# Storing an expert's tile outputs in sorted order and gathering them back during the second attention, with the second expert matrix read where it lies

## Chip, cores and metric

One NeuronCore of a Trainium2 chip runs the whole program. The metric is device time in microseconds (us) of one execution; lower is better. An execution's profile has the engines PE (TensorE; its weight loads are listed as PEld), DVE (VectorE), ACT (ScalarE), POOL (GpSimd) and SP (SyncE), and the DMA engines that serve SP's and POOL's queues.

## What is computed

`x` is 16 batches of 256 tokens of 128 numbers, in float32. Four steps follow each other; each normalizes its input and its output over the 128 numbers and adds the result to `x`:

1. an attention of 16 heads;
2. a layer of 8 experts: a router picks one expert for each token, and that expert computes `relu(x W1 + b1) W2 + b2`, which is scaled by the token's gate;
3. a causal attention of 16 heads;
4. a feed-forward with two experts and a shared part.

```
x = x + ln(attn0(ln(x)))
x = x + ln(sum_e gate_e * (relu(ln(x) @ W1[e] + b1[e]) @ W2[e] + b2[e]))
x = x + ln(causal_attn(ln(x)))
x = x + ln(routed2(ln(x)) + shared(ln(x)))
```

## The kernel before, in words

Every engine has an instruction stream of its own, written out by hand; the engines wait for one another on counting semaphores. There is no planner: the order on an engine is the order of the calls.

**Routed stage** (step 2, `routed` on each engine). The 4096 tokens are counted by expert and given *slots*, so that 128 consecutive slots hold tokens of one expert: 39 sorted tiles (`SLOT_TILES`). Two index tables are made on DVE (`sort`, L1303): `token` (which token a slot holds) and `owner` (to which row of the result a slot goes). A sorted tile passes through these steps:

- SP, `load` (L669): it reads the tile's expert number from SBUF into a register (`value_load`, L671), waits until the output of the tile four before it has been made, and copies that expert's whole pack (W1, W2, b1, b2: 1156 words for each of 128 partitions, 578 KB) from `pack` into one of four ring places of `tile_pack` (L673).
- POOL, `gather` (L848): an indirect DMA brings the tile's 128 rows of 512 bytes from `routed_x` in DRAM to `s_x`, also a ring of four.
- PE: `tile_transpose` (L1696), `tile_hidden` (four products with W1 from the ring, L1704) and `tile_out` (four products with W2 from the ring, L1713), staggered by `run_tiles` (L538) so that tile s+2 is transposed, s+1 meets W1 and s meets W2 in one turn. ACT and DVE take out the hidden halves (L1054, L1382), DVE adds b2 and writes `s_y` (`tile_out`, L1385 to L1389), a ring of four.
- POOL, `give_back` (L855): an indirect DMA scatters the 128 rows of `s_y` to `routed_y` in DRAM, in token order, by `owner` (L859).

On POOL `gather` of tile s+4 and `give_back` of tile s-1 take turns (L874 to L880).

**Return.** When all the scatters have landed, SP loads the results in token order with eight plain DMAs of 512 tokens (a *block*, four tiles; L690) into `results`, and then the weights of the last step. DVE waits for a block in `route_post_stats` (L1125); `route_post_moments`, POOL's `route_post`, DVE's `route_post_norm` and POOL's `route_add` (L763) normalize it and add it to `x`.

**Second attention** (`attention(att[1])`, `run_attention` L561). An *iteration* has 12 *slots*; each engine goes through them in its own order, and one batch is attended to in an iteration, while the batches after it are prepared. Iterations run from -4; those from 2 to 9 are a hardware loop. Block 0 is normalized at iteration -4 (`neighbours`), blocks 1, 2 and 3 at -3, -1 and 1 (`RESULTS_IN`, L485), blocks 4 to 7 at the odd iterations of the loop, 3, 5, 7 and 9. DVE does a block's work between its row maxima: `RESULT_SLOTS` (L1147) puts the statistics in slot 2, the moments in slot 3 and the normalization in slot 6. PE may be ahead of DVE's row maxima by the two banks that the scores alternate between. POOL's calls in one iteration (L823) are `split_low`, `route_post`, `split_max`, `route_add`, `pre_norm` and, last, `post_norm`. At the start of this attention PE passes its time with products of ones, `keep_warm` (L1494): 64 after the last routed tile and 32 an iteration later (L1756).

Of the kernel before, what the change touches and what calls it, by code (L numbers as in the profile page):

```python
# [11 lines left out]
P = 128  # L12
D = 128
# [33 lines left out]
W1_AT, W2_AT, B1_AT, B2_AT = 0, FF, FF + FC * D, FF + FC * D + FC  # L47
PACK = B2_AT + D
# [55 lines left out]
class RoutedSignals:  # L104


    def __init__(self, sem):
# [41 lines left out]
        self.w_in = [sem(f"r_w_in{i}") for i in range(PACK_RING)]  # L149
        self.returned = [sem(f"r_returned{i}") for i in range(PACK_RING)]  # L150
# [127 lines left out]
def sandwich_kernel(nc, x_in, w_qkv0, w_o, b_o, r_w, r_b, fw1, fb1, fw2, fb2, w_qkv1, b_qkv1,  # L278
                    gate_w, ew1, eb1, ew2, eb2, sw1, sb1, sw2, sb2, out):
    with ExitStack() as ctx:  # L280
# [83 lines left out]
        places_i = y[:].rearrange("p a t d -> p (a t d)")[:, D:D + SLOT_TILES].bitcast(mybir.dt.int32)  # L364
        numbers_i = y[:].rearrange("p a t d -> p (a t d)")[:, 2 * D:2 * D + 2 * TILES].bitcast(mybir.dt.int32)\
            .rearrange("p (s t) -> p s t", s=2)
        places = sb("places", [P, SLOT_TILES])
# [19 lines left out]
        owner = sb("owner", [P, SLOT_TILES], mybir.dt.uint32)  # L387
# [20 lines left out]
        unowned = carve(sorting, SLOT_TILES)  # L408
# [30 lines left out]
        results = carve(routed_results, TILES, D)  # L439
# [18 lines left out]
        routed_y = nc.dram_tensor("routed_y", [(TILES + SLOT_TILES) * P, D], FP32, kind="Internal").ap()  # L458
# [26 lines left out]
        RESULTS_IN = {-3: (1, 1), -1: (2, 0), 1: (3, 1)}  # L485

# [74 lines left out]
        def run_attention(eng, a, iteration, before=lambda i: None):  # L561
# [3 lines left out]
            for i in range(-4, 2):  # L565
                before(i)
                iteration(*attention_schedule(a, i, i), i, RESULTS_IN.get(i) if a.causal else None)
# [12 lines left out]
        def _(sp):  # L580
# [16 lines left out]
            def load_expert(e):  # L597

                one = bass.ds(e, 1)
                sp.dma_start(pack[:, one, W1_AT:W2_AT].rearrange("p e w -> p (e w)"),  # L600
                             fw1[one].rearrange("e d f -> d (e f)")).then_inc(weights_r, 16)
                sp.dma_start(pack[:, one, W2_AT:B1_AT].rearrange("p e (c d) -> p (e c) d", c=FC),
                             fw2[one].rearrange("e (c p) d -> p (e c) d", p=P)).then_inc(weights_r, 16)

            def load_router():

                sp.dma_start(pack[:, :, B2_AT:PACK], fb2.unsqueeze(0).to_broadcast([P, EXPERTS, D])).then_inc(weights_r, 16)
# [13 lines left out]
            def attention(a):  # L621
# [28 lines left out]
                def iteration(prepare, project, find_max, fold_max, attend, finish, i=None, result=None):  # L650
# [18 lines left out]
            def load(s):  # L669
# [18 lines left out]
            for ring in range(PACK_RING):  # L688
# [1144 lines left out]
```

## Time and profile before

| | us |
|---|---|
| median of 3 runs | 936.3 (936.15 to 937.85) |
| the profiled execution | 935.09 |
| its span, first to last instruction | 933.3 |
| mean granted clock of TensorE | 0.960 of full speed |

All rows below are from that one execution; times in them count from its first instruction. A row of a *timeline* is: start, duration (us), engine, line of the kernel, operation, output<-input, how many instructions were merged into the row, and in brackets how long the engine had been idle and what ended that. In a *window* row each engine has its busy time and, in brackets, its instructions, and the last three columns are TensorE's granted clock (1.00 is 2.4 GHz, 0.50 is 1.2 GHz), the busy share of the DMA engines and GB/s. "To landing" is the time from the issue of a DMA until its last byte has been reported.

### The profile page before, as it was taken

How to read it: one execution, taken by the hardware profiler on the slowest of the kernel's cores; microseconds unless marked ns; L12 is line 12 of the kernel's file. 1: busy time of each engine (PE TensorE's matmuls, PEld its weight loads, DVE VectorE, ACT ScalarE, POOL GpSimd, SP SyncE). 2: the span in 40 equal slices, each digit the busy share in tenths (PEclk: the TensorE clock that was granted, in tenths of full speed). 3: DMA queues.
4: the chain of work that ended last, by engine and by line, in shares of the span. 5: the costliest groups of instructions: out<-in, count | busy, mean ns of one | idle time of the engine just before them, and what ended most of it. 6: DMA issues, size and time to landing. Idle time of an engine off the chain costs nothing.

```text
span 933.3 us, 22099 instructions
## 1 busy us (share of the span) xinstructions
PE 855.1 (92%) x7299; PEld 593.4 (64%) x7299; DVE 535.9 (57%) x1590; ACT 473.7 (51%) x959; POOL 449.8 (48%) x650
## 2 busy tenths in 40 slices
PE   5799999999988879888878999999999899999995
PEld 2366666666646448777445767666776577777774
DVE  2778787878896364333256786877676513332221
ACT  2177777777756214333013666666665644444442
POOL 6335555546323227777345465655552524444440
PEclk8599999999999989999987999999999999999998
DMA  4554545453312027776643434233332000000000
GB/s 110 142 143 128 148 112 153 119 149 104 108 32 66 13 112 283 290 284 232 180 134 90 121 87 122 87 112 94 108 101 54 3 1 12 12 11 11 11 12 22
DMA packets 70474, 95.97 MB, mean 103 GB/s; under 512 B 7683, under 2 KB 58147, under 8 KB 65795
## 3 DMA queue, kind: packets, MB, share of 16 engines
q1 hardware_dynamic: 67907, 89.94, 32.6%
q0 software_dynamic: 2496, 5.12, 2.0%
q8 instruction: 40, 0.66, 0.3%
q14 instruction: 31, 0.25, 0.1%
HBM read 51.74 MB, written 19.33 MB: 76 GB/s over the span
## 4 chain that ended last, share of the span: by engine, by line
PE 57%; DVE 12%; DMA 10%; POOL 9%; issue 8%; ACT 2%; SPq 1%; DVEq 0%; POOLq 0%; ACTq 0%
PE banks L1604 9%; PE banks L1790 8%; PE banks L1569 8%; PE banks L1781 8%; PE banks L1589 7%; DMA q_stack<-mT 4%; DVE nmax L1172 4%; DMA q_stack<-qk_dram 3%; PE banks L1546 3%; POOL routed_y L859 3%; PE banks L1586 3%; POOL work L852 2%; PE banks L1566 2%; PE banks L1614 2%; DMA work<-routed_x,token 2%
## 5 line engine op out<-in xcount | busy, mean ns | idle before, releaser
L1172 DVE TENSOR_REDUCE nmax<-banks 128x2 f32<-128x512 f32 (+1 forms) x448 | 298.4, 685 | 123.3 <-PE banks L1569 119.2
L982 ACT ACTIVATE stage<-banks 128x512 f32<-128x512 f32 x448 | 260.4, 600 | 121.4 <-PE banks L1589 117.7
L1569 PE MATMUL banks<-k_stack,q_stack 72*128 72x256 bf16 (+1 forms) x1024 | 180.4, 270 | 14.6 <-DMA q_stack<-qk_dram 6.6
L1589 PE MATMUL banks<-q_stack,k_stack 75*128 75x256 bf16 (+1 forms) x1024 | 172.5, 261 | 4.3 <-DMA q_stack<-mT 2.4
L1569 PEld LDWEIGHTS banks<-k_stack,q_stack 72*128 72x128 bf16 x1024 | 91.2, 100 | 55.0 <-DVE nmax L1172 25.3
L1604 PE MATMUL banks<-stage,v 128*32 128x256 f32 (+1 forms) x2048 | 124.3, 360 | 1.4 <-ACT stage L982 1.4
L1790 PEld LDWEIGHTS banks<-late 128*128 128x128 f32 x768 | 98.9, 192 | 38.2 <-issue 38.2
L1589 PEld LDWEIGHTS banks<-q_stack,k_stack 75*128 75x128 bf16 x1024 | 89.3, 98 | 49.5 <-issue 23.6
L1079 ACT ACTIVATE late<-banks,late 128x512 f32<-128x512 f32 x96 | 66.0, 687 | 82.7 <-PE banks L1781 82.7
L786 POOL TENSOR_TENSOR work<-work 128x512 f32<-128x512 f32 x32 | 37.1, 1159 | 138.2 <-ACT work L965 138.2
L1790 PE MATMUL banks<-late 128*128 128x128 f32 x768 | 99.8, 275 | 0.0
L1781 PE MATMUL banks<-late 128*128 128x512 f32 x192 | 95.6, 593 | 0.0
L1604 PEld LDWEIGHTS banks<-stage,v 128*32 128x32 f32 x2048 | 53.6, 109 | 47.6 <-issue 15.6
L1566 PE MATMUL banks<-mask_q,ident_bf 128*128 128x256 bf16 (+1 forms) x192 | 61.5, 320 | 8.8 <-DVE nmax L1172 6.3
L1586 PE MATMUL banks<-mask_k,ident_bf 128*128 128x256 bf16 (+1 forms) x192 | 60.5, 315 | 2.7 <-DMA q_stack<-mT 1.5
L989 ACT ACTIVATE work<-banks 128x512 f32<-128x512 f32 x64 | 38.2, 598 | 48.4 <-PE banks L1604 48.3
L1496 PE MATMUL banks<-ones_bf 128*128 128x512 bf16 x225 | 57.3, 419 | 2.6 <-POOL ids_i L727 2.2
L1435 DVE TENSOR_TENSOR late<-banks,late 128x512 f32<-128x512 f32 x8 | 5.5, 692 | 88.4 <-PE banks L1790 88.4
L1382 DVE TENSOR_SCALAR work<-banks,late 128x128 f32<-128x128 f32 x78 | 23.8, 348 | 54.0 <-PE banks L1704 54.0
L852 POOL DMA_INDIRECT work<-routed_x,token x39 | 37.9, 972 | 33.7 <-DVE owner L1372 22.1
L903 POOL TENSOR_TENSOR late<-late,neg_half 128x4 f32<-128x4 f32 x8 | 8.1, 1018 | 85.9 <-DVE late L1445 85.9
L812 POOL TENSOR_TENSOR post_rstd<-post_ve,neg_half 128x2 f32<-128x2 f32 x32 | 22.6, 708 | 54.3 <-DVE post_nmean L1220 54.3
(200 smaller groups left out, 1299.3 us busy)
## 6 DMA issues: line engine op xcount, KB each, us to landing
late<-late SPq DMA_DIRECT2D x39, 578.0 KB, 3.4
k_stack<-qk_dram SPq DMA_DIRECT2D x32, 576.0 KB
q_stack<-qk_dram SPq DMA_DIRECT2D x96, 192.0 KB
qk_dram<-work SPq DMA_DIRECT2D x64, 192.0 KB, 2.3
late<-L_ffn_W SPq DMA_DIRECT2D x16, 256.0 KB, 6.6
late<-routed_y SPq DMA_DIRECT2D x8, 256.0 KB, 4.4
out<-x SPq DMA_DIRECT2D x7, 256.0 KB, 2.3
x<-L_attn_x SPq DMA_DIRECT2D x3, 512.0 KB, 8.4
```

The source lines that it names most:

```text
L852: pool.indirect_dma_start(s_x[:, ring, :], None, routed_x, bass.IndirectOffsetOnAxis(token[:, s:s + 1], 0))\
L982: act.activation(probs[:, m % RING, j:j + heads, q0:SEQ], ps_st[:, a.bank(b, u, T_BANKS), 0:heads * (SEQ - q0)].rearrange("p (h q) -> p h ...
L1079: act.activation(f_h[:, u % 4, :], hidden_bank(u), ACT.Relu, bias=mb1[:, u // FC, u % FC:u % FC + 1])\
L1172: dve.tensor_reduce(nmax[:, b.pair, qt, h:h + heads], ps_s[:, a.bank(b, u, S_BANKS), :].rearrange("p (h k) -> p h k", h=heads), AX.X, ALU.max,
L1496: pe.matmul(banks[:, 3, :].rearrange("p (n d) -> p n d", d=P), ones_bf[:], wide_ones, start=True, stop=True)
L1566: pe.matmul(bank[:, :, keys - P:keys], ident_bf[:], mask_q[:].unsqueeze(1).to_broadcast([P, heads, P]), start=True, stop=False, skip_group ...
L1569: last = pe.matmul(bank[:, h, :], q_stack[0:STACK, b.ring, h0 + h, qt * P:(qt + 1) * P], k_stack[0:STACK, b.ring, h0 + h, 0:keys], start=n ...
L1586: pe.matmul(bank[:, :, 0:P], ident_bf[:], mask_k[:].unsqueeze(1).to_broadcast([P, heads, P]), start=True, stop=False, skip_group_check=True)
L1589: last = pe.matmul(bank[:, h, :], k_stack[0:SHIFT + PARTS, b.ring, h0 + h, kt * P:(kt + 1) * P], q_stack[0:SHIFT + PARTS, b.ring, h0 + h, ...
L1604: last = pe.matmul(ps_o[VW * j:VW * (j + 1), quarter % 2, q0:SEQ], v[:, b.ring, kt, quarter * HPQ + j, :], probs[:, m % RING, j, q0:SEQ], ...
L1781: pe.matmul(hidden_bank(u), mw1[:, m, c * P:(c + 1) * P], f_xT[:, pair, m, :], start=True, stop=True)\
L1790: last = pe.matmul(y_bank(pair)[:, t, :], f_h[:, u % 4, t * P:(t + 1) * P], mw2[:, m, c, :], start=u == 0 and t == 0, stop=u == UNITS - 1, ...
```

## The change

- `tile_out` no longer needs a scatter: SP stores `s_y` plainly, in sorted order, to `sorted_y` in DRAM (`keep`), right behind the `load` of the same loop step. `owner`, `places` and POOL's `give_back` go. All 39 gathers of POOL follow one another.
- A table `slot_of` (the slot of each token) takes the place of `owner`. POOL brings the results back with indirect DMAs, four for each block (`take_back`): blocks 0 and 1 at the end of the routed stage, blocks 2 and 3 at the end of POOL's iterations -2 and 0, blocks 4 to 7 at the end of its even iterations 2, 4, 6 and 8. In the loop it first copies the block's four columns of `slot_of` to `slot_now`. `back` holds two blocks.
- DVE's wait in slot 2 of the next iteration is now for these four gathers.
- The pack is laid out anew, with W2 last; SP's `load` copies W1, b1 and b2 alone (644 words). PE reads the expert's number itself (`value_load`) in each `tile_out` and takes W2 from `pack` where it lies.

```diff
-W1_AT, W2_AT, B1_AT, B2_AT = 0, FF, FF + FC * D, FF + FC * D + FC
-PACK = B2_AT + D
+W1_AT, B1_AT, B2_AT, W2_AT = 0, FF, FF + FC, FF + FC + D
+PACK = W2_AT + FC * D
...
-        results = carve(routed_results, TILES, D)
+        back = carve(routed_results, 2, TPK, D)
...
         RESULTS_IN = {-3: (1, 1), -1: (2, 0), 1: (3, 1)}
+        RETURNS = {-2: (2, 0), 0: (3, 1)}
...
                 for j in range(RING):
                     results_of = (turn * (RING // 2) + (4 + j // 2), j // 2) if a.causal and j % 2 else None
-                    iteration(*attention_schedule(a, turn * RING + (2 + j), 2 + j), None, results_of)
+                    returns_of = (turn * (RING // 2) + (4 + j // 2), j // 2) if a.causal and j % 2 == 0 else None
+                    iteration(*attention_schedule(a, turn * RING + (2 + j), 2 + j), None, results_of, returns_of)
...
-                sp.dma_start(tile_pack[:, s.ring, :], pack[:, bass.ds(e, 1), :].rearrange("p e w -> p (e w)"))\
+                sp.dma_start(tile_pack[:, s.ring, 0:W2_AT], pack[:, bass.ds(e, 1), 0:W2_AT].rearrange("p e w -> p (e w)"))\
                     .then_inc(rt.w_in[s.ring], 16)
+            def keep(s, n):
+                sp.dma_start(sorted_y[bass.ds(n * P, P), :], s_y[:, s.ring, :]).then_inc(rt.returned[s.ring], 16)
...
                 for j in range(PACK_RING):
-                    load(sorted_tile(turn, j, PACK_RING))
+                    s = sorted_tile(turn, j, PACK_RING)
+                    load(s)
+                    keep(s, turn * PACK_RING + j)
...
-            for k in range(BLOCKS):
-                sp.dma_start(results[:, k * TPK:(k + 1) * TPK, :],
-                             routed_y[k * BLOCK:(k + 1) * BLOCK, :].rearrange("(t p) d -> p t d", p=P))\
-                    .then_inc(rt.loaded[k] if k < 4 else rt.loaded_rest, 16)
...
                     if finish:
                         post_norm(finish)
+                    if returned is not None:
+                        take_back(*returned)
...
+            def take_back(k, pair):
+                if isinstance(k, int):
+                    slots = slot_of[:, k * TPK:(k + 1) * TPK]
+                else:
+                    slots = slot_now[:]
+                    pool.tensor_copy(slots, slot_of[:, bass.ds(k * TPK, TPK)]).then_inc(rt.slots_copied, 1)
+                    wait_alone(pool, rt.slots_copied, k - 3, consts)
+                for t in range(TPK):
+                    pool.indirect_dma_start(back[:, pair, t, :], None, sorted_y,
+                                            bass.IndirectOffsetOnAxis(slots[:, t:t + 1], 0))\
+                        .then_inc(rt.loaded[k] if isinstance(k, int) else rt.loaded_rest, 16)
...
-                pool.wait_ge(rt.owners, 2)
-                for s in range(PACK_RING):
-                    gather(s)
-                for s in range(SLOT_TILES + 1):
-                    if s + PACK_RING < SLOT_TILES:
-                        gather(s + PACK_RING)
-                    if s >= 1:
-                        give_back(s - 1)
+                pool.wait_ge(rt.owners, 1)
+                for s in range(SLOT_TILES):
+                    gather(s)
+                pool.wait_ge(rt.owners, 2)
+                for ring in range(PACK_RING):
+                    pool.wait_ge(rt.returned[ring], 16 * len(range(ring, SLOT_TILES, PACK_RING)))
+                take_back(0, 0)
+                take_back(1, 1)
...
             def route_post_stats(k, pair):
                 if isinstance(k, int):
-                    dve.wait_ge(rt.loaded[k], 16)
+                    dve.wait_ge(rt.loaded[k], 16 * TPK)
                 else:
-                    dve.wait_ge(rt.loaded_rest, 16 * (BLOCKS - 4))
+                    wait_alone(dve, rt.loaded_rest, 16 * TPK * (k - 3), consts)
...
+                e = pe.value_load(expert[0:1, bass.ds(s.n, 1)], min_val=0, max_val=EXPERTS - 1)
                 for c in range(FC):
-                    last = pe.matmul(tile_bank(s.pair), s_h[:, s.pair, c, :], tile_pack[:, s.ring, W2_AT + c * D:W2_AT + (c + 1) * D],
-                                     start=c == 0, stop=c == FC - 1)
+                    w2 = pack[:, bass.ds(e, 1), W2_AT + c * D:W2_AT + (c + 1) * D].rearrange("p e w -> p (e w)")
+                    last = pe.matmul(tile_bank(s.pair), s_h[:, s.pair, c, :], w2, start=c == 0, stop=c == FC - 1)
```

Left out of this diff are the new names in the argument lists, the changed offsets of b1 and b2, the smaller tables, and the waits on constants, whose count falls with `places`.

## Rows read from the trace of the kernel before

**Rows 1.** Windows: routed stage, start of the second attention, its steady part.

```profile
351.22:444.74 93.52, 81.09 (x636) 73.85 (x635) 33.97 (x113) 33.30 (x110) 69.22 (x71) 1.00 0.75 272
480.00:500.00 20.00, 15.84 (x84) 9.95 (x83) 14.86 (x40) 3.58 (x8) 10.11 (x16) 0.67 0.47 135
520.00:640.00 120.00, 116.08 (x1315) 83.28 (x1314) 91.72 (x280) 73.93 (x142) 73.80 (x118) 1.00 0.35 99
```

**Rows 2.** Timeline of the routed stage: outputs, PE's turns, POOL's two DMAs.

```profile
351.22 0.29 DVE L1388 TENSOR_TENSOR stage<-banks,late 128x128 f32<-128x128 f32 x1 [0.28 <-PE banks L1713]
351.26 0.97 PEld L1704 LDWEIGHTS banks<-work,late 128*128 128x128 f32 x8 [0.16 <-issue]
353.15 0.97 PEld L1704 LDWEIGHTS banks<-work,late 128*128 128x128 f32 x8
...
396.77 0.97 POOL L852 DMA_INDIRECT work<-routed_x,token  x1 [0.30 <-issue]
398.04 0.99 POOL L859 DMA_INDIRECT routed_y<-stage,owner  x1 [0.31 <-issue]
...
441.37 0.97 PEld L1704 LDWEIGHTS banks<-work,late 128*128 128x128 f32 x8
444.45 0.29 DVE L1388 TENSOR_TENSOR stage<-banks,late 128x128 f32<-128x128 f32 x1 [0.70 <-PE banks L1713]
```

**Rows 3.** SP's instructions by line: duration in ns, minimum/median/maximum; L671, L673, L615.

```profile
L671 SPq TENSOR_LOAD <-expert x39: 263/291/577, 332.8 to 434.3; - x39
...
DMA to landing us min/median/max: 3.2/3.4/4.4
...
L615 SPq DMA_DIRECT2D routed_x<-xn x4: 360/362/365, 272.7 to 297.0; - x4
...
DMA to landing us min/median/max: 2.3/2.3/2.4
```

**Rows 4.** Timeline of SP: the first four loads, which wait for no output.

```profile
333.75 4.88 SPq L673 DMA_DIRECT2D late<-late  x4
```

**Rows 5.** Timeline of the return and of the products of ones.

```profile
444.80 13.99 PE L1496 MATMUL banks<-ones_bf 128*128 128x512 bf16 x64 [0.39 <-DVE stage L1388]
451.39 0.87 DVE L1109 BATCH_NORM_STATS2 r_st<-late 128x6 f32<-128x128 f32 x4 [6.65 <-DMA late<-routed_y]
453.14 1.04 POOL L757 TENSOR_TENSOR r_rstd<-r_ve,neg_half 128x4 f32<-128x4 f32 x1 [6.87 <-DVE r_nmean L1123]
464.12 9.54 PE L1496 MATMUL banks<-ones_bf 128*128 128x512 bf16 x32
```

**Rows 6.** Timeline of POOL: one of the gathers that follow one another.

```profile
346.43 0.94 POOL L852 DMA_INDIRECT work<-routed_x,token  x1 [0.31 <-issue]
```

**Rows 7.** The 39 gathers of L852, from issue to landing.

```profile
DMA to landing us min/median/max: 2.6/3.3/4.1
```

**Rows 8.** Timeline of the second attention around three blocks' statistics.

```profile
481.83 0.61 POOL L779 TENSOR_TENSOR xn<-xn,rstd 128x256 f32<-128x256 f32 x1
487.21 0.86 DVE L1109 BATCH_NORM_STATS2 r_st<-late 128x6 f32<-128x128 f32 x4
...
511.49 0.61 POOL L779 TENSOR_TENSOR xn<-xn,rstd 128x256 f32<-128x256 f32 x1
519.05 0.86 DVE L1109 BATCH_NORM_STATS2 r_st<-late 128x6 f32<-128x128 f32 x4
...
578.02 0.72 POOL L821 TENSOR_TENSOR x<-x,o 128x256 f32 x1 [0.26 <-POOL o L817]
582.46 0.86 DVE L1109 BATCH_NORM_STATS2 r_st<-late 128x6 f32 x4
583.24 0.67 DVE L1172 TENSOR_REDUCE nmax<-banks 128x2 f32<-128x512 f32 x1
584.75 0.28 PE L1566 MATMUL banks<-mask_q,ident_bf 128*128 128x256 bf16 x1
```

**Rows 9.** The chain of work that ended last, 540 to 660 us: start, us, what.

```profile
582.66 0.36 DVE r_st L1109 x2
```

More of the change, by code:

```diff
@@ L566, in run_attention @@
                 before(i)
[L567 removed]
+                iteration(*attention_schedule(a, i, i), i, RESULTS_IN.get(i) if a.causal else None,
+                          RETURNS.get(i) if a.causal else None)
             turns = (BATCHES - 5) // RING
@@ L648, in stack, with iteration @@
                         sp.dma_start(q_stack[rows, b.ring, :, :], parts[0].rearrange("c i n -> i c n")).then_inc(sig.stacked, 16)
-                def iteration(prepare, project, find_max, fold_max, attend, finish, i=None, result=None):
+                def iteration(prepare, project, find_max, fold_max, attend, finish, i=None, result=None, returned=None):
                     if i == BATCHES - 2 and not a.causal:
@@ L821, in post_norm, with iteration @@
                     pool.tensor_tensor(xs, xs, t[:, q], ALU.add).then_inc(sig.x_out, 1)
-                def iteration(prepare, project, find_max, fold_max, attend, finish, i=None, result=None):
+                def iteration(prepare, project, find_max, fold_max, attend, finish, i=None, result=None, returned=None):
                     routes = {} if a.causal else {13: ((), (0, 1)), 14: ((2,), (3, 4)), 15: ((5, 6), ())}
@@ L994, in onT_out, with iteration @@
                     act.activation(onT[:], ps_shared[a.shared["on"]][:, 0:SEQ], ACT.Copy).then_inc(sig.onT_sb, 1)
-                def iteration(prepare, project, find_max, fold_max, attend, finish, i=None, result=None):
+                def iteration(prepare, project, find_max, fold_max, attend, finish, i=None, result=None, returned=None):
                     for slot in range(a.slots):
@@ L1127, in route_post_stats @@
                 if isinstance(k, int):
-                    dve.wait_ge(rt.loaded[k], 16)
+                    dve.wait_ge(rt.loaded[k], 16 * TPK)
                 else:
-                    dve.wait_ge(rt.loaded_rest, 16 * (BLOCKS - 4))
-                block_stats(k, pair, results, rt.post_stats)
+                    wait_alone(dve, rt.loaded_rest, 16 * TPK * (k - 3), consts)
+                for t in range(TPK):
+                    dve.bn_stats(r_st6[:, pair, t, :], back[:, pair, t, :]).then_inc(rt.post_stats, 1)
             def route_post_moments(k, pair):
@@ L1142, in route_post_norm @@
                     tile = bass.ds(k * TPK + t, 1)
-                    rows = results[:, tile, :].rearrange("p a d -> p (a d)")
+                    rows = back[:, pair, t, :]
                     dve.tensor_scalar(rows, rows, r_nmean[:, tile], r_rstd[:, tile], ALU.add, ALU.mult).then_inc(rt.post_norm, 1)
@@ L1220, in post_moments, with iteration @@
                     dve.tensor_scalar(post_nmean[:, q, :], post_mv[:, q, :, 0], -1.0, None, ALU.mult).then_inc(sig.post_ve, 1)
-                def iteration(prepare, project, find_max, fold_max, attend, finish, i=None, result=None):
+                def iteration(prepare, project, find_max, fold_max, attend, finish, i=None, result=None, returned=None):
                     for slot in range(a.slots):
@@ L1370, in sort @@
                 dve.tensor_scalar(token[:], number, -1.0, 0.0, ALU.add, ALU.max).then_inc(rt.owners, 1)
-                step(dve.scalar_tensor_tensor(unowned, number, 0.0, places[:], ALU.is_equal, ALU.mult))
-                dve.scalar_tensor_tensor(owner[:], unowned, -1.0, number, ALU.add, ALU.add).then_inc(rt.owners, 1)
+                dve.tensor_copy(slot_of[:], slot_f).then_inc(rt.owners, 1)
                 dve.wait_ge(rt.exps, 1)
@@ L1629, in project_out, with iteration @@
                     last.then_inc(sig.y_ps, 1)
-                def iteration(prepare, project, find_max, fold_max, attend, finish, i=None, result=None):
+                def iteration(prepare, project, find_max, fold_max, attend, finish, i=None, result=None, returned=None):
                     if finish:
```

43 lines of the change are left out of this document (19 added, 24 removed).

## Prediction

> **What bounds the kernel now.** I read the table of windows first. From the first routed output to the last (351.22 to 444.74) the clock is full, yet PE's weight loads fill only 73.85 of 93.5 us and the DMA engines are busy for 0.75 of the time [rows 1]. The timeline says who sets the pace there: POOL issues one gather and one scatter a tile, 0.97 + 0.31 + 0.99 + 0.30 = 2.57 us, with no idle time but the gap between two issues, while PE, when nothing holds it, starts one tile's W1 products 1.89 us after another's (351.26, 353.15) [rows 2]. The 39 outputs stand (444.45 - 351.22) / 38 = 2.45 us apart [rows 2]: POOL is the bound of this stage, and the change takes one of its two DMAs away.
>
> Next I read the second attention. In its steady part PE is busy for 116 of 120 us and DVE for 92 [rows 1]. The chain of waits, which at most places runs through PE, passes through DVE's statistics of a returned block [rows 9], in each of the odd iterations of the loop. So what DVE loses at that place is lost to the end. Before the change DVE never waits there after block 0, since all results lie in SBUF.
>
> **Part 1, the routed stage.** POOL's pace falls to one gather a tile, 0.94 + 0.31 = 1.25 us [rows 6]. Who is next?
>
> PE: 1.89 us a tile, plus what its new register load adds. The trace has this load on SP only: 263 to 577 ns, median 291 [rows 3]. With the register operations around it I estimate 0.8 to 1.1 us of PE's sequencer. It can start when DVE's half of the hidden layer is out, and while it runs PE has a transpose and eight W1 passes queued, about 1.0 us of work. So PE's pace is 1.9 to 2.1.
>
> SP: the first four loads, which wait for no output, span 4.88 us [rows 4]. The last issue in it is about 0.5 us, so (4.88 - 0.5) / 3 = 1.45 us a load, and I estimate 0.2 more for the wait and the loop's branch. The store now stands behind it in the same stream: an issue of 0.36 us, from the stores of L615 [rows 3], and 0.2 for its address and the gap. That makes 2.2 us a tile, with no wait in it. SP becomes the bound.
>
> Load 4 is issued when the first output is there, at 351.5; 34 more loads at 2.2 us end at 426.3. The shorter load lands in an estimated 2.9 us, between 2.3 of a store and 3.4 of the old load [rows 3], and from a tile's W1 products to its output, when it is last, go 444.74 - 441.37 = 3.4 us [rows 2]. The last output comes at 432.6 instead of 444.74: **-12.1 us**. Bounds: PE's free pace, 351.5 + 38 x 1.89 = 423.3, gives -21.4. In the other direction the trace has no register load on PE, and the rival below is the end.
>
> The Trainium skill ("DMA: Bandwidth & Descriptors", section "Latency and other measured facts") puts a floor of about 600 ns under a register load from memory. By it SP's tile would be 0.3 us longer, and with 34 x 0.3 = 10 us the total would be 958. The rows show 263 ns and a median of 291 on this chip [rows 3], so the measurement decides and 2.2 stands.
>
> DVE's wait for a free place of `s_y`, now for SP's store, is hidden: the store has nearly four turns, 8.8 us, against some 4 us of issue, queue and landing. The smaller load only takes bytes off DMA engines that were not the bound. The operations taken from POOL's start and DVE's sort are 0.2 us each; I cost them at nothing.
>
> **Part 2, the return.** Before, POOL starts block 0's power (453.14) 8.4 us after the last output [rows 2, 5]. After: the last store lands 0.1 + 2.3 us after the output [rows 3]; POOL then issues eight gathers, 0.3 + 8 x 1.25 = 10.3 us, and its power stands behind them. Block 0's own data are earlier: fourth issue at 2.4 + 0.3 + 3.75 = 6.5, landing 2.8 later, statistics and moments 453.14 - 451.39 = 1.75 [rows 5], 11.0 in all. So 2.4 + 10.3 + 0.3 = 13.0 against 8.4: **+4.6** (4.0 to 6.0, if the last weights, which SP now issues at the same time, hold the gathers up). Block 1 is on hand before DVE asks for it.
>
> **Part 3, the gathers inside the attention.** A block's gathers are issued behind POOL's last step of an even iteration, and DVE wants them in slot 2 of the next. The timeline shows block 5. POOL is through at 578.02 + 0.72 = 578.74, DVE starts the statistics at 582.46 [rows 8]. Copying the slots, the wait for that copy and the first start take an estimated 0.6 us; the fourth gather starts 3 x 1.25 later, at 583.1, and lands in 2.6 to 4.1 us, median 3.3 [rows 7]. That median is from a stage where the DMA engines are busy for 0.75; here it is 0.35 [rows 1], nearer to the low end, so I take 2.8, and 0.15 for a slow first issue: 586.05. **DVE waits 3.6 us.** Behind the wait in its stream stands the row maximum of slot 3 (583.24 before); PE, two banks ahead, reaches the scores that need its bank at 584.75 [rows 8], and so stands still from there for about 3 us. The maxima that follow come late too, and as PE has 4 us of slack in 120 [rows 1] I count the whole wait. Four blocks of the loop: 4 x 3.6 = **+14.4** (4 x 2.7 if PE is held only from 584.75, to 4 x 4.7 with a landing of 4.1).
>
> Block 2: POOL is free at 482.44, so the fourth gather lands at 482.44 + 0.3 + 3.75 + 2.8 = 489.3, and DVE asks at 487.21 [rows 8]; it waits 2.1, of which some 0.6 are hidden, because POOL was the later one there: **+1.5** (0 to 2.5). Block 3: POOL is free at 512.10, landing at 519.0, DVE at 519.05 [rows 8]: nothing.
>
> **Part 4, the clock.** At the start of the second attention PE has gaps, and the granted clock between 480 and 500 is 0.67, while it is 1.00 in the steady part, where PE has none [rows 1]. One fall made 32 products of ones take 9.54 us, which at the full clock (64 in 13.99) take 7.0: 2.5 us [rows 5]. The change makes five new gaps: after the first 64 products of ones, where block 0 is now 4.6 us later, and in the four waits. I take 1 us for the first and 0.5 for each wait, **+3** (0 to 11).
>
> **Sum:** -12.1 + 4.6 + 14.4 + 1.5 + 3 = +11.4. The profiled execution took 935.1 us, 1.2 under the median of the runs, so 946.5 in its terms and **947.7** beside 936.3.
>
> **Rivals.**
>
> *The wait is soaked up (faster).* Place: odd iterations, slots 3 to 11. DVE has 28 us of idle time in 120 [rows 1]; if PE and DVE catch up before the next iteration, Part 3 and its clock cost nothing: -12.1 + 4.6 + 1 = -6.5, about 930. It decides if less than some 1 us of each wait reaches the end. Against it: the chain already passes there [rows 9], and PE cannot run faster than it does. Chance 0.08.
>
> *PE's register load waits for the products ahead of it.* Then 0.9 us a tile is bare: 2.8, and the last output is at 351.5 + 38 x 2.8 = 457.9, +13.2 instead of -12.1: total about 973. For it: no row has this load on PE. Against: in the trace PE's waits and register operations run while earlier products are still under way. Chance 0.07.
>
> *POOL's gathers are slow beside a busy DVE.* In the routed stage DVE is busy for 34 of 93.5 us, here for 92 of 120 [rows 1]. If an issue took twice its 1.25 us, each of the four waits would be 5 us longer: about 968. Against: POOL's arithmetic runs there now beside DVE. Chance 0.05. The Trainium skill ("DMA: Bandwidth & Descriptors", section "SWDGE vs HWDGE vs iDMA") says that GpSimd writes descriptors into SBUF state from which VectorE can lock it out in its two-port modes, which would be such a mechanism; no row here shows a DMA issued by POOL beside a VectorE this busy.
>
> **How the numbers follow.** Forecast 0.80, the three rivals 0.20. About 0.2%, 1.9 us, is what a measurement can tell from no change. The forecast's good ends together (-21.4 + 4 + 10.8) are faster than before, its bad ends (-4 for the stage, 6, 19, 2.5, 11) pass 965; I give 0.04 of it to faster and 0.06 to the same. With the soaked-up wait: faster 0.12, same 0.06, slower 0.82. The range, 932 to 966, leaves out the soaked-up wait, the serial load, and the doubled issue.
>
> **What would show it.** Outputs some 2.2 us apart, SP without idle time between issues, POOL waiting; block 0's power 13 us after the last output; in odd iterations an idle stretch of DVE of 3 to 4 us before L1109's successor, released by a gather, and right behind it PE waiting for the row maximum. It is wrong if DVE doesn't wait there, if the outputs come under 1.95 or over 2.5 us apart, or if the iterations of the loop are as long as before.

## The result, and the profile after

The changed kernel takes 978.7 us (970.1 to 981.2, 4 runs) against 936.2: 1.041 times as long, 95% interval 1.037 to 1.046. The forecast was 947.7, slower, with a range of 932 to 966. The sign is right, the size is not.

The executions reach the token table, one of the last steps of the sort, at 342 to 353 us, as the clock stands in the first attention, which the change leaves alone. So stages are counted from the start of that instruction (before 342.20, after 343.80) to the start of the last output. "Return" is from the end of the last output (0.3 us later) to POOL's power of block 0, "rest" from there to the end of the span.

| us | before | forecast | after |
|---|---|---|---|
| token table to the last output | 102.2 | 90.1 (-12.1) | 100.0 (-2.2) |
| return | 8.4 | 13.0 (+4.6) | 14.7 (+6.3) |
| rest | 480.2 | 499.1 (+14.4 + 1.5 + 3) | 516.2 (+36.0) |

Nearly all of the loss lies in the rest, and the gain ahead of it hardly came. Windows of the kernel after, in the order of [rows 1] and then one short stretch (columns: busy time of PE, PEld, DVE, ACT, POOL with counts, granted clock, DMA share, GB/s):

```profile
353.98:444.09 90.11, 84.02 (x636) 74.55 (x634) 33.94 (x113) 33.15 (x110) 30.16 (x32) 1.00 0.55 180
480.00:500.00 20.00, 11.65 (x52) 7.13 (x52) 7.40 (x20) 3.70 (x8) 11.63 (x13) 0.69 0.47 128
520.00:640.00 120.00, 107.47 (x1117) 74.88 (x1115) 77.20 (x231) 63.12 (x122) 71.33 (x111) 0.91 0.34 95
573.10:579.90 6.80, 6.11 (x38) 3.89 (x39) 6.36 (x27) 1.26 (x3) 2.92 (x7) 0.50 0.21 58
```

In the routed stage POOL's busy time has fallen from 69 to 30 us, as forecast, but 38 intervals still take 89.8 us, 2.36 each. In the steady part of the attention PE has lost 8.6 us of its 120, and the clock is no longer 1.00.

**Routed stage.** Timeline of SP and of the outputs in the kernel after:

```profile
393.81 0.54 SPq L675 DMA_DIRECT2D late<-late  x1
394.23 0.29 DVE L1398 TENSOR_TENSOR stage<-banks,late 128x128 f32<-128x128 f32 x1 [0.63 <-PE banks L1725]
394.56 0.42 SPq L680 DMA_DIRECT2D sorted_y<-stage  x1
396.15 0.29 DVE L1398 TENSOR_TENSOR stage<-banks,late 128x128 f32<-128x128 f32 x1 [0.40 <-PE banks L1725]
396.28 0.54 SPq L675 DMA_DIRECT2D late<-late  x1
```

And the register loads and SP's weight loads by line (ns minimum/median/maximum, first and last start):

```profile
L673 SPq TENSOR_LOAD <-expert x39: 264/545/616, 334.4 to 435.5; - x39
...
L1722 PEldq TENSOR_LOAD <-expert x39: 297/307/601, 351.6 to 441.8; - x39
...
L675 SPq DMA_DIRECT2D late<-late x39: 514/528/640, 335.3 to 436.5; - x39
```

One tile of SP is 396.28 - 393.81 = 2.47 us: the load's issue 0.54, the store's 0.42, and 1.3 from the store's end to the next load. The output that this load waits for, the one at 394.23, was long there. In these 1.3 us lies the register load, whose median is 0.545 where [rows 3] had 0.291. From 355 to 437 us the trace shows SP waiting for nobody: SP sets the pace here.

**Return.** Timeline after ([rows 5] show 451.39 and 453.14 for the last two):

```profile
443.80 0.29 DVE L1398 TENSOR_TENSOR stage<-banks,late 128x128 f32<-128x128 f32 x1 [1.48 <-PE banks L1725]
444.49 0.93 SPq L701 DMA_DIRECT2D late<-L_ffn_w  x1
...
450.79 0.94 POOL L869 DMA_INDIRECT late<-sorted_y,slot_of  x1 [0.30 <-issue]
451.33 0.43 SPq L710 DMA_DIRECT2D late<-L_ffn_sb  x1
...
455.78 0.94 POOL L869 DMA_INDIRECT late<-sorted_y,slot_of  x1 [0.30 <-issue]
457.07 0.87 DVE L1142 BATCH_NORM_STATS2 r_st<-late 128x6 f32<-128x128 f32 x4 [12.98 <-DMA late<-sorted_y,slot_of]
458.81 1.05 POOL L760 TENSOR_TENSOR r_rstd<-r_ve,neg_half 128x4 f32<-128x4 f32 x1 [2.09 <-DVE r_nmean L1133]
```

Block 0's fourth gather is issued at 450.79 and its data are there at 457.07, 6.3 us later, beside the weights' loads that SP issues from 444.49 to 451.33. POOL is through with its eight gathers at 456.7 and waits 2.09.

**Attention.** Block 4 in the kernel after, the first of the loop, to be held against block 5 before in [rows 8]:

```profile
564.00 0.72 POOL L824 TENSOR_TENSOR x<-x,o 128x256 f32 x1 [0.27 <-POOL o L820]
565.67 1.07 POOL L869 DMA_INDIRECT late<-sorted_y,slot_now  x1 [0.81 <-POOL slot_now L866]
569.55 0.95 POOL L869 DMA_INDIRECT late<-sorted_y,slot_now  x1 [0.30 <-issue]
572.27 0.87 DVE L1142 BATCH_NORM_STATS2 r_st<-late 128x6 f32<-128x128 f32 x4 [3.84 <-DMA late<-sorted_y,slot_now]
573.06 0.67 DVE L1183 TENSOR_REDUCE nmax<-banks 128x2 f32<-128x512 f32 x1
573.79 0.40 PE L1576 MATMUL banks<-mask_q,ident_bf 128*128 128x256 bf16 x1 [2.99 <-DVE nmax L1183]
```

This is the chain that the prediction drew: fourth gather, landing 2.7 us after its issue began, VectorE's wait of 3.84, the row maximum behind it, PE idle for 2.99. Behind it comes what was under-priced: PE then runs for 6.8 us at 1.2 GHz (the last window above). VectorE's waits for the six blocks 2 to 7 are 4.6, 4.0, 3.8, 5.4, 3.8 and 3.6, 25.2 together (block 4 stands above and block 3 below; these are the other four):

```profile
499.14 0.87 DVE L1142 BATCH_NORM_STATS2 r_st<-late 128x6 f32<-128x128 f32 x4 [4.59 <-DMA late<-sorted_y,slot_of]
...
611.14 0.87 DVE L1142 BATCH_NORM_STATS2 r_st<-late 128x6 f32<-128x128 f32 x4 [5.37 <-DMA late<-sorted_y,slot_now]
...
647.80 0.87 DVE L1142 BATCH_NORM_STATS2 r_st<-late 128x6 f32<-128x128 f32 x4 [3.80 <-DMA late<-sorted_y,slot_now]
...
684.66 0.87 DVE L1142 BATCH_NORM_STATS2 r_st<-late 128x6 f32<-128x128 f32 x4 [3.58 <-DMA late<-sorted_y,slot_now]
```

The other 36.0 - 25.2 = 10.8 us of the rest remain to be explained.

Blocks 2 and 3 were to wait 1.5 and 0. Block 3 in the kernel after:

```profile
524.03 0.81 SPq L646 DMA_DIRECT2D k_stack<-qk_dram  x1
...
524.88 2.03 SPq L650 DMA_DIRECT2D q_stack<-qk_dram  x3
...
527.98 0.94 POOL L869 DMA_INDIRECT late<-sorted_y,slot_of  x1 [0.30 <-issue]
535.22 0.87 DVE L1142 BATCH_NORM_STATS2 r_st<-late 128x6 f32<-128x128 f32 x4 [4.02 <-DMA late<-sorted_y,slot_of]
```

The fourth gather takes 7.2 us to be there, behind a stack load of 576 KB and three of 192 KB issued just before it. The windows from the fourth issue to VectorE's start, blocks 3 and 4:

```profile
528.00:535.20 7.20, 5.56 (x65) 3.87 (x57) 1.30 (x2) 4.25 (x9) 3.81 (x4) 1.00 0.53 133
569.60:572.30 2.70, 1.20 (x21) 0.59 (x13) 0.03 (x1) 0.77 (x2) 2.54 (x3) 1.00 0.22 59
```

DMA share 0.53 where the landing is 7.2, 0.22 where it is 2.7.

### The profile page after: what moved, and what is told of

It reads as the page before. It is cut to its first block, busy times and chain, and to the rows that moved or that the text cites. A ratio compares the mean times of both kernels' runs of the same rounds, so it can differ in the third digit from the quotient of the medians.

```text
span 975.0 us, 22503 instructions
## 1 busy us (share of the span) xinstructions
PE 879.8 (90%) x7299; PEld 606.2 (62%) x7300; DVE 536.8 (55%) x1589; ACT 473.6 (49%) x959; POOL 441.9 (45%) x645
## 4 chain that ended last, share of the span: by engine, by line
PE 53%; DMA 12%; DVE 10%; issue 9%; SPq 7%; POOL 7%; ACT 2%; POOLq 0%; DVEq 0%; ACTq 0%
PE banks L1802 8%; PE banks L1614 8%; PE banks L1793 7%; PE banks L1579 7%; PE banks L1599 7%; DMA q_stack<-mT 5%; DVE nmax L1183 3%; DMA q_stack<-qk_dram 3%; PE banks L1556 3%; SPq L673 2%; PE banks L1596 2%; POOL late L869 2%; DMA late<-sorted_y,slot_of 2%; PE banks L1576 2%; SPq L675 2%
## 5 line engine op out<-in xcount | busy, mean ns | idle before, releaser
L1579 PE MATMUL banks<-k_stack,q_stack 72*128 72x256 bf16 (+1 forms) x1024 | 186.3, 277 | 13.7 <-DMA q_stack<-qk_dram 6.1
L1599 PE MATMUL banks<-q_stack,k_stack 75*128 75x256 bf16 (+1 forms) x1024 | 176.0, 265 | 4.3 <-DMA q_stack<-mT 2.2
L1579 PEld LDWEIGHTS banks<-k_stack,q_stack 72*128 72x128 bf16 x1024 | 94.1, 103 | 56.2 <-DVE nmax L1183 24.5
L1614 PE MATMUL banks<-stage,v 128*32 128x256 f32 (+1 forms) x2048 | 127.6, 368 | 1.4 <-ACT stage L992 1.4
L1802 PEld LDWEIGHTS banks<-late 128*128 128x128 f32 x768 | 98.9, 192 | 38.2 <-issue 38.2
L1802 PE MATMUL banks<-late 128*128 128x128 f32 x768 | 99.8, 275 | 0.0
L1576 PE MATMUL banks<-mask_q,ident_bf 128*128 128x256 bf16 (+1 forms) x192 | 65.0, 338 | 25.8 <-DVE nmax L1183 23.0
L1725 PE MATMUL banks<-late,work 128*128 x312 | 44.6, 286 | 2.9 <-issue 1.3
```

The lines of the kernel that those rows point to most:

```text
L1576: pe.matmul(bank[:, :, keys - P:keys], ident_bf[:], mask_q[:].unsqueeze(1).to_broadcast([P, heads, P]), start=True, stop=False, skip_group ...
L1579: last = pe.matmul(bank[:, h, :], q_stack[0:STACK, b.ring, h0 + h, qt * P:(qt + 1) * P], k_stack[0:STACK, b.ring, h0 + h, 0:keys], start=n ...
L1599: last = pe.matmul(bank[:, h, :], k_stack[0:SHIFT + PARTS, b.ring, h0 + h, kt * P:(kt + 1) * P], q_stack[0:SHIFT + PARTS, b.ring, h0 + h, ...
L1614: last = pe.matmul(ps_o[VW * j:VW * (j + 1), quarter % 2, q0:SEQ], v[:, b.ring, kt, quarter * HPQ + j, :], probs[:, m % RING, j, q0:SEQ], ...
L1725: last = pe.matmul(tile_bank(s.pair), s_h[:, s.pair, c, :], w2, start=c == 0, stop=c == FC - 1)
L1802: last = pe.matmul(y_bank(pair)[:, t, :], f_h[:, u % 4, t * P:(t + 1) * P], mw2[:, m, c, :], start=u == 0 and t == 0, stop=u == UNITS - 1, ...
```

## The experiments

All are changed kernels with one edit unless it is said otherwise. The stages are those of the table above, from each kernel's own profiled execution. The first output comes 8.6 to 10.3 us behind the point from which they are counted, so a difference of 1 to 2 us in the first stage shows nothing by itself. Median times and ratios are against the runs of the kernel before on the same chip.

| run | median us | ratio, 95% interval | outputs apart | to the last output | return | rest |
|---|---|---|---|---|---|---|
| before | 936.2 | | 2.45 | 102.2 | 8.4 | 480.2 |
| after | 978.7 | 1.041 (1.037 to 1.046) | 2.36 | 100.0 | 14.7 | 516.2 |
| e1_act_store | 974.8 | 1.036 (1.027 to 1.044) | 2.23 | 94.1 | 14.6 | 513.9 |
| e2_copy_w2 | 983.6 | 1.047 (1.039 to 1.054) | 2.59 | 107.1 | 12.3 | 515.3 |
| e3_gathers_first | 948.4 | 1.010 (1.002 to 1.018) | 2.36 | 98.9 | 14.7 | 484.6 |
| e4_weights_after | 975.4 | 1.038 (1.029 to 1.046) | 2.36 | 98.9 | 12.6 | 513.1 |
| e5_only_in_place | 937.1 | 1.000 (0.996 to 1.004) | 2.47 | 103.6 | 7.2 | 481.3 |
| e7_fill | 964.5 | 1.029 (1.024 to 1.035) | 2.37 | 99.8 | 15.3 | 504.7 |
| e8_all | 934.9 | 0.998 (0.995 to 1.000) | 2.23 | 94.7 | 13.0 | 484.7 |
| e9_all_expert_early | 928.8 | 0.990 (0.986 to 0.994) | 2.01 | 85.4 | 13.0 | 483.8 |
| e10_store_first | 970.4 | 1.035 (1.030 to 1.041) | 2.28 | 96.9 | 15.6 | 514.0 |
| e11_second_block_later | 926.0 | 0.986 (0.983 to 0.990) | 2.01 | 85.2 | 11.5 | 484.9 |

**Gathers at the start of the iteration** (e3_gathers_first).

```diff
+                    if returned is not None:
+                        take_back(*returned)
                     if project:
                         split_low(project)
...
                     if finish:
                         post_norm(finish)
-                    if returned is not None:
-                        take_back(*returned)
```

> The changed kernel with each block's gathers at the start of POOL's even iteration instead of its end; nothing else moves. Theory (VectorE's waits of 3.6 to 5.4 us for the gathers, with the stretches at 1.2 GHz behind them, are the loss in the second attention): the six steps of 4.7, 5.5, 5.7, 6.6, 5.4 and 5.4 us go, 33 us, and the kernel takes 945 to 948. Rival (POOL's time for the gathers is the loss, wherever they stand): POOL has about 5 us idle ahead of its first step of an iteration, the gathers take 5.6 to 6; if what exceeds it reaches the end, 951; if all of it does, 970 or more.

The rest falls by 31.6 us, 33 were expected, and the time to 948.4. VectorE's waits from 520 to 640 us show no returned block any more; this is the whole answer, and the one wait in it of some size was there before the change too:

```profile
DVE nmax L1183 <- PE banks L1579: 29.2, 41, 1.9
DVE r_ve L1130 <- DVE r_mv L1126: 0.5, 3, 0.2
```

So the waits with what follows them are the loss, and not the number of gathers or their landing, which still takes 3.6 to 5.6 us for blocks 2 and 3 (for blocks 4 to 7, which nobody waits for now, the trace has no landing). Of what is left, 484.6 against 480.2, 2.0 us lie ahead of block 2's statistics, where the kernel after has lost 1.7 beside its wait. In the five steps from block 2 to block 7 each step is 0.2 to 0.7 us longer, 2.6 together. There `split_low` begins at 584.19, 5.8 us after POOL's step before it ended, where before it was 3.6 (567.79 after 564.21); that this delay of POOL is the price is likely, but no run tested it.

**Filling PE's idle time** (e7_fill).

```diff
+                        if result is not None and (not isinstance(result[0], int) or result[0] > 1) and slot == 5:
+                            pe.wait_ge(sig.qk_sb, 2 * (project.n + 1))
+                            for _ in range(14):
+                                pe.matmul(ps_shared[a.shared["qk"]].rearrange("p (n d) -> p n d", d=P), ones_bf[:], wide_ones,
+                                          start=True, stop=True)
                         if finding:
                             scores(finding, (slot - a.maxima_at) % a.slots)
```

> The changed kernel with 14 products of ones (0.22 us each, 3.1 in all) on PE in the odd iterations of blocks 2 to 7, at the place where PE stands idle for 3.0 to 4.5 us while VectorE waits for the gathers. They add work and compute nothing that is used. Theory (each wait costs itself and then some 1.6 us more because the clock is at 1.2 GHz for 6.8 us behind it): with PE busy the clock stays at 2.4 GHz in the loop, the steps of 5.4 to 6.6 us shrink to 3.6 to 5.4, and the kernel takes 969 to 972. Rival (the stretches at 1.2 GHz cost nothing, or come anyway): 977 to 980, or more if the products come late.

The time is below the theory's range. The steady window of this kernel:

```profile
520.00:640.00 120.00, 114.89 (x1214) 78.94 (x1211) 77.40 (x230) 67.65 (x131) 76.32 (x114) 1.00 0.37 103
```

The 14 products in its timeline, the wait beside which they lie, and PE's next step:

```profile
567.70 3.19 PE L1672 MATMUL banks<-ones_bf 128*128 128x512 bf16 x14
569.23 0.87 DVE L1142 BATCH_NORM_STATS2 r_st<-late 128x6 f32<-128x128 f32 x4 [3.73 <-DMA late<-sorted_y,slot_now]
570.75 0.28 PE L1576 MATMUL banks<-mask_q,ident_bf 128*128 128x256 bf16 x1
```

VectorE still waits (23.5 us for the six blocks, 1.7 less than after), the granted clock is 1.00, and the rest is 11.5 us shorter. Where the other 9.8 us lie can be read from block to block. Before, 31.6 to 31.8 us pass from one block's statistics to the next. After, the steps from block 2 to block 7 are longer by the wait and by another 0.2, 1.5, 1.8, 1.1 and 1.7 us; here that surplus is -0.2 to 0.2. It is small behind block 2, where the clock is low in the kernel before as well [rows 1]. Behind block 7 the kernel after takes 2.9 us more than the kernel before. Some 1.3 of them are the fifth stretch: e2, e4 and e10, with the same stretch there, take 1.3 more. The other 1.6 go with one more stretch of the kernel after, at the end of the attention:

```profile
784.70:788.10 3.40, 3.19 (x13) 2.72 (x14) 2.66 (x17) 1.36 (x3) 2.90 (x4) 0.51 0.03 5
```

Of the other profiled executions only e5, which keeps the old return, and e8 have one like it, at about 747 us, so it is not put down to the change. So a stretch of 6.8 us at 1.2 GHz costs 1.1 to 1.8 us beyond its wait, and five of them some 7.4. Adding work to PE that nobody uses made the kernel faster.

**The stores on ScalarE's queue** (e1_act_store). `keep` becomes an instruction of ScalarE, issued behind its part of the next tile's hidden layer.

```diff
-                    keep(s, turn * PACK_RING + j)
...
+            def keep(s):
+                act.wait_ge(rt.y_sb, s.n + 1)
+                act.dma_start(sorted_y[bass.ds(s.n * P, P), :], s_y[:, s.ring, :]).then_inc(rt.returned[s.ring], 16)
```

> The changed kernel with the 39 stores of outputs issued on ScalarE's queue, one tile later, instead of SP's. In the changed kernel the outputs stand 2.36 us apart. Theory (SP's stream sets that pace: load, store, register load, 2.2 to 2.5 us a tile without a wait): SP's turn falls to about 1.7, PE is next with 2.0 to 2.1, so the last output comes 38 x 0.3 = 11 us earlier and the kernel takes about 967. Rival (PE with its register load sets the pace): outputs stay 2.36 apart, 978 to 979.

Outputs 2.23 us apart, between the two expectations: SP was the bound and now waits for an output ahead of 32 of its loads, but PE comes right behind it, at 2.23 and not at 2.0 to 2.1. The stage gains 5.9 us where 11 were expected, and the time is 974.8, not 967. PE's register load, 0.307 in the kernel after, has a median of 0.532 here:

```profile
L1718 PEldq TENSOR_LOAD <-expert x39: 299/532/858, 360.5 to 445.3; - x39
```

**W2 copied again** (e2_copy_w2).

```diff
-                sp.dma_start(tile_pack[:, s.ring, 0:W2_AT], pack[:, bass.ds(e, 1), 0:W2_AT].rearrange("p e w -> p (e w)"))\
+                sp.dma_start(tile_pack[:, s.ring, :], pack[:, bass.ds(e, 1), :].rearrange("p e w -> p (e w)"))\
...
-                e = pe.value_load(expert[0:1, bass.ds(s.n, 1)], min_val=0, max_val=EXPERTS - 1)
```

> The changed kernel with W2 copied into the tile's place by SP again, so that PE has no register load; the stores and the gathers inside the attention stay. Theory (SP's issues set the pace): SP's stream has the same instructions, outputs stay 2.3 to 2.4 us apart, 978 within 3. Rival (PE's register load sets it): outputs at 2.2 or less, 972 or less. Third (bytes: the load is 578 KB again instead of 322): outputs over 2.45 apart, 982 or more.

The rival falls: without a register load on PE the stage is slower. The theory's number missed as well, and the third theory's came. The trace puts it into SP's stream: the same register load has a median of 857 ns here, 0.31 more than in the kernel after, the outputs are 0.23 further apart, and PE waits 27 times for a late load. The two rows, by line and from the waits between 362 and 455 us:

```profile
L673 SPq TENSOR_LOAD <-expert x39: 288/857/1022, 341.6 to 450.6; - x39
```

```profile
PE banks L1714 <- DMA late<-late: 17.7, 27, 1.3
```

So the bytes may have lengthened SP's turn after all, by way of the register load; that the copy alone does it is not shown, since PE's register load went in the same edit.

**Store ahead of the load** (e10_store_first). `keep` moves between SP's register load and its weight load.

```diff
                 after(sp, rt.y_sb, s.n - PACK_RING + 1)
+                if n is not None:
+                    keep(s, n)
                 sp.dma_start(tile_pack[:, s.ring, 0:W2_AT], pack[:, bass.ds(e, 1), 0:W2_AT].rearrange("p e w -> p (e w)"))\
```

> The changed kernel with SP's three steps of a tile in another order: register load, store of the old output, load of the new weights, so that the next register load stands right behind the weights' load, as in the kernel before (median 291 ns there, 545 behind the store). Theory (the register load takes longer behind the store, and SP's stream sets the pace): register load back under 0.35, outputs 2.1 to 2.25 us apart instead of 2.36, 5 to 9 us shorter, 970 to 974. Rival (two issues a tile make the register load long in any order): 0.5 to 0.6 us, outputs 2.36 apart, 978.

The register loads of SP and of PE in this kernel:

```profile
L673 SPq TENSOR_LOAD <-expert x39: 263/274/583, 332.9 to 430.6; - x39
...
L1722 PEldq TENSOR_LOAD <-expert x39: 298/574/714, 350.3 to 437.3; - x39
```

SP's is short again, as the theory had it, so its place in the stream matters. But now PE's is long, the outputs are 2.28 apart, and the stage gains 3 us and not 5 to 9. The median of 970.4 lies in the theory's range by luck: the profiled execution has a longer return, and a rest that is 2.2 us shorter, 1.6 of them because it lacks the stretch at 784.7. The two engines have nearly the same turn; shortening one shows the other.

**Weights after the blocks** (e4_weights_after).

```diff
             after(sp, rt.y_sb, SLOT_TILES)
+            for k in range(2):
+                sp.wait_ge(rt.loaded[k], 16 * TPK)
```

> The changed kernel with SP's loads of the last stage's weights issued only when blocks 0 and 1 have landed. In the changed kernel block 0's statistics start 6.3 us after its fourth gather was issued and its power 14.7 us after the last output. Theory (these loads hold the first gathers up): the fourth gather lands in about 3 us, the power comes 12.5 to 13 us after the last output, when POOL is through with its eight gathers, and the kernel is 2 us shorter, 976 to 977. Rival (the gathers are slow by themselves): 14.7 and 978 to 979 as before.

The fourth gather is issued at 458.65 and the statistics begin at 461.13, 2.5 us later instead of 6.3. POOL's power follows its last gather without a wait, 12.6 us after the last output: the bound that the prediction had assumed. What the loads cost differs between executions: in e2, which doesn't hold them back, the fourth gather is there after 4.3 us and the power comes at 12.3.

```profile
458.65 0.94 POOL L871 DMA_INDIRECT late<-sorted_y,slot_of  x1 [0.30 <-issue]
461.13 0.87 DVE L1144 BATCH_NORM_STATS2 r_st<-late 128x6 f32<-128x128 f32 x4 [9.15 <-DMA late<-sorted_y,slot_of]
463.64 0.94 POOL L871 DMA_INDIRECT late<-sorted_y,slot_of  x1 [0.30 <-issue]
464.61 1.05 POOL L762 TENSOR_TENSOR r_rstd<-r_ve,neg_half 128x4 f32<-128x4 f32 x1
```

The landing of these eight gathers by line:

```profile
DMA to landing us min/median/max: 2.4/2.4/2.5
```

**One half alone** (e5_only_in_place): the kernel before with W2 read in place.

```diff
+                e = pe.value_load(expert[0:1, bass.ds(s.n, 1)], min_val=0, max_val=EXPERTS - 1)
                 for c in range(FC):
-                    last = pe.matmul(tile_bank(s.pair), s_h[:, s.pair, c, :], tile_pack[:, s.ring, W2_AT + c * D:W2_AT + (c + 1) * D],
-                                     start=c == 0, stop=c == FC - 1)
+                    w2 = pack[:, bass.ds(e, 1), W2_AT + c * D:W2_AT + (c + 1) * D].rearrange("p e w -> p (e w)")
+                    last = pe.matmul(tile_bank(s.pair), s_h[:, s.pair, c, :], w2, start=c == 0, stop=c == FC - 1)
```

> The kernel before with one half of the change: W2 read in place, by a register load on PE, and SP's load cut from 578 KB to 322; the scatters and the plain results stay as before. Theory (POOL's two DMAs a tile, 2.57 us, bound the stage): outputs stay 2.4 to 2.5 us apart and the kernel takes 934 to 938. Rival (PE's register load is on the path): outputs over 2.5 apart, 939 or more. Third (the load's bytes were holding something up): outputs 2.3 or less, 930 or less.

No difference, 0.996 to 1.004: while POOL's two DMAs set the pace, neither PE's register load nor the smaller copy shows.

**The edits together** (e8_all: e1, e3 and e4; e9_all_expert_early: PE's register load ahead of the transpose of two tiles later as well).

```diff
-                for stage, ahead in ((transpose, 2), (hidden, 1), (result, 0)):
+                for stage, ahead in ((first, 0), (transpose, 2), (hidden, 1), (result, 0), (kept, -1)):
...
+            def tile_expert(s):
+                of_tile[0] = pe.value_load(expert[0:1, bass.ds(s.n, 1)], min_val=0, max_val=EXPERTS - 1)
```

> Three of the edits together: the stores on ScalarE's queue, each block's gathers at the start of POOL's even iteration, the last stage's weights loaded when blocks 0 and 1 have landed. If they add up from the token table to the end of the span (631.2 us in the changed kernel, 32.8, 8.3 and 2 to 6 shorter by the runs of each), 584 to 588 against 591 of the kernel before: 929 to 933, under 936.2. If a gain is lost (POOL's gathers against the first iterations, ScalarE's issues against the hidden layers), 936 or more.

> The three edits, and PE's register load moved ahead of the transpose of two tiles later, so that it runs beside the products of the tile before. With the stores off SP the outputs stood 2.23 us apart. Theory (PE's sequencer, with a register load of 0.3 to 0.7 us and the address operations in one place, is the bound there): outputs 2.0 to 2.1 apart, 5 to 8 us less than the three edits alone, 923 to 928. Rival (another engine bounds the stage at 2.2): within 2 us of the three edits alone.

e8 missed its expectation by 2 to 6 us. Stage by stage nothing is lost (94.7 as in e1, 13.0 for 12.6, 484.7 as in e3). The sum was made wrongly, from whole spans: what e1 and e4 differed by in the rest (2.3 and 3.1 us) was no gain of theirs; 1.6 of each is the stretch at 784.7, which neither has. e9 kept its expectation in the pace, outputs 2.01 us apart with PE's register load back at 0.302, and in the gain over e8, 6.1 us; its 928.8 lies just above the 923 to 928. The stage is 16.9 us shorter than before. With that the changed design is 1.0% faster than the kernel before (0.6 to 1.4).

**Block 1 later** (e11_second_block_later): e9 with block 1's gathers behind POOL's first iteration, and SP waiting for block 0 alone.

```diff
                 take_back(0, 0)
-                take_back(1, 1)
...
+                    if i == -4 and a.causal:
+                        take_back(1, 1)
```

> The version with the three edits and the early register load, and block 1's four gathers moved from the end of the routed stage to the end of POOL's first iteration of the second attention. Theory (behind the last output POOL's eight gathers are the bound of block 0's power once the weights are out of the way): the power comes 11.2 to 11.6 us after the last output instead of 13.05, 1.5 to 2 us shorter, 926 to 927.5. Rival (VectorE and PE then wait for block 1 as they did for the later blocks): 929 or more, with a wait of VectorE for block 1's data.

The power comes at 11.5 us, as expected, but VectorE now waits 8.7 us for block 1, and 1.1 of the 1.5 us are given back in the rest. 926.0 is the fastest median; the intervals of e9 and e11 overlap, so that the two differ is not shown.

## Why the prediction was right in its sign and wrong in its size

The sum was 946.5 for an execution that took 976.8. The difference of 30.3 us: 1.6 lie ahead of the token table, the rest in the terms. The chain of the loop was right; what failed is the size of four terms: SP's turn of 2.2 us, the landing of 2.8 us for blocks 2 and 3, the 0.5 us for the clock behind a wait, and, least, block 0's landing.

**Part 1 failed in size, 9.9 us.** That SP becomes the bound held (e1, e2, e10). "2.2 us a tile" did not: the 34 loads from 354.40 to 436.5 are 2.41 apart, 7.3 us more. Load 4 was issued 1.3 us later behind the token table than forecast, and from the last load to the end of the last output it took 7.6 us and not 6.3. No one step makes the 0.21 us a tile. The first four loads, from which the 1.45 us a load came, are rows of the stream before in which the register loads were long already. The three between them:

```profile
L671 SPq TENSOR_LOAD <-expert x3: 291/537/561, 334.4 to 337.2; - x3
```

Their mean is 0.46 and the median after 0.545, 0.08 more. The store's issue has a median of 0.43, not 0.36, 0.07 more. The last 0.06 lies in the gaps, which were estimates. Nor was PE free at 1.9 to 2.1: that its register load hides beside the transpose and the W1 products is shown wrong by e1 (2.23) and e9 (2.01 once it is moved). And that the smaller load only takes bytes off DMA engines that were not the bound is in doubt: with the bytes back, e2's outputs stand 0.23 us further apart.

The Trainium skill ("DMA: Bandwidth & Descriptors", section "Latency and other measured facts") has a floor of about 600 ns for a register load. As a floor the runs contradict it: the medians are 268 and 274 ns on SP in e1 and e10, 302 and 307 on PE in e9 and after. As a price it is near SP's 545. But the estimate of 958 set it against the median of 291, while the 1.45 us already held 0.46. Set against 0.46, that floor gives 0.14 us a tile more, an estimate of some 952. That 958 lies nearer to the result than 947.7 is luck, since most of the gap lies in other terms.

**Part 2 was 1.7 us short.** The return took 14.7 us where the forecast had 13.0; the eight gathers were not the bound, block 0's landing beside the weights' loads was. The upper bound of 6.0 named them, and 6.3 is just past it. e4 shows both: with the loads held back the eight gathers are the bound, at 12.6.

**Part 3, the loop, held.** The four waits were 16.6 us where the forecast had 14.4, and e3 shows that these waits are the loss. Blocks 2 and 3 failed: their waits were 4.6 and 4.0 where the sum had 1.5 and 0, 7.1 us more. The step is the landing of 2.8, taken because the DMA share of the whole steady part is 0.35. Right behind the stack loads it was 5.7 and 7.2. That the stack loads are the cause is read from the windows; no run moved them. The trace of the kernel before could have told: in the stretches that the gathers of blocks 2, 3 and 5 were to fill by the forecast, the DMA share was 0.54, 0.53 and 0.38.

```profile
482.40:489.30 6.90, 5.58 (x29) 3.85 (x28) 4.97 (x17) 1.85 (x4) 1.42 (x3) 0.73 0.54 153
512.10:519.00 6.90, 6.84 (x78) 4.86 (x76) 3.75 (x7) 4.10 (x10) 0.00 (x0) 1.00 0.53 137
578.70:586.00 7.30, 7.30 (x82) 5.42 (x81) 5.22 (x18) 5.29 (x12) 2.38 (x4) 1.00 0.38 108
```

**Part 4 failed in size, 7.8 us.** The rest lost 10.8 us beside the waits where the forecast had 3. I took 0.5 us for each of four waits. e7 shows 1.1 to 1.8, between my 0.5 and the 2.5 of the row that I had for a fall [rows 5], and five such stretches, as I had not counted block 3's: some 7.4 us where the sum had 2. Behind block 2, which I had not counted either, it is 0.2. The 1.6 at 784.7 belong to that one execution. Ahead of block 2's statistics 1.7 us are lost beside the wait where I had 1; e7 and e3 lose 1.4 and 2.0 there too, and what they consist of stays open.

**The rivals.** The wait is not soaked up: the rest grew by more than the waits. POOL's gathers are not slowed: their median is 947 ns in the loop against 0.94 us in [rows 6]. The kernel after alone would be a weak test, as VectorE is busy for only 0.87 of the 4.83 us in which block 4's four gathers are issued. In e3 one of them, at 581.97, is issued while VectorE is busy for 0.91 of 0.94 us, and it takes 0.94 as well. The two windows, after and e3:

```profile
565.67:570.50 4.83, 4.83 (x59) 3.48 (x48) 0.87 (x2) 3.55 (x7) 3.91 (x4) 1.00 0.55 161
...
581.97:582.91 0.94, 0.94 (x19) 0.47 (x18) 0.91 (x4) 0.47 (x1) 0.94 (x1) 1.00 0.36 105
```

The Trainium skill ("DMA: Bandwidth & Descriptors", section "SWDGE vs HWDGE vs iDMA") says that VectorE in its two-port modes can lock GpSimd out while it writes descriptors; these rows show no such delay, and the trace does not tell in which mode VectorE ran.

PE's register load did reach the path once SP was out of the way, but as 0.2 us a tile, not 0.9.

## What to carry to other kernels

When a transfer is moved to where it is needed, ask not how long it takes on average but what is on the queues at that minute, and issue it one step earlier: here the same gathers, at the start of an iteration instead of its end, were worth 30 us. Price a stall of TensorE with what the clock takes after it, not with the stall alone. Where two engines have nearly the same turn, work out both streams instruction by instruction, look at what a measured turn already holds, and give an estimated gap a range: 0.21 us in each of 34 tiles was 7.3 us here.

## What the runs showed of the hardware that was not expected

A register load from SBUF has no one duration. On SP the medians were 268, 274, 545 and 857 ns in e1, e10, after and e2, with the same 39 loads; on PE 302 to 574. Where SP's was short, PE's was long in e1 and e10, though not in e5 (270 and 303) and e9 (268 and 302). What decides it stays open.

Where PE stood idle for 2.7 to 4.5 us the granted clock fell to 1.2 GHz for 6.8 us, in five iterations of the changed kernel one like the other, at 1.1 to 1.8 us each beyond the stall. With products of ones in that time it stayed at 2.4 GHz.

A gather of 128 rows landed in 2.7 us at a DMA share of 0.22, in 7.2 at 0.53 behind the stack loads, in 6.3 beside the weights, and in 2.4 to 2.5 in e4, where the weights were held back.
